# Constant sums set by set, a rearranged fill, and three weight pieces moved into the second stage

## What was changed

Constant sums run set by set, each set after its own copy; in the last sequence the first set's copy waits for its own four transposes alone. In the fill ScalarE normalises three tiles of sequence 1 and VectorE one (before, two each), and VectorE forms the first constant row by itself. The last three pieces of the first weight, rounded before by ScalarE and VectorE inside the attention, go to GpSimd after the root of the x scale. The pieces are taken in the order 0, 2, 4, 6, 1, 3, 5, 7, so that the first four hold hidden blocks 0 to 7; TensorE waits for the others at block 8 of the first group. Squares and largest values of the last sequences are reordered, and the first quantisation has one block on VectorE and three on ScalarE.

```diff
+        EARLY = 5
+        PIECE = [0, 2, 4, 6, 1, 3, 5, 7]
...
 def load_w2(q):
-    if q < PIECES - CAST:
-        sp.wait_ge(w1q_done, q + 1)
-    else:
-        sp.wait_ge(w1v_done, q - PIECES + CAST + 1)
+    sp.wait_ge(w1q_done, PIECE.index(q) + 1)
...
 # GpSimd, fill, and after the attention
-            constant_bias(0)
...
             nc.gpsimd.tensor_tensor(XROOT, XALL, half[:, 0:1], ALU.pow).then_inc(xs_pow, 1)
+            for n in range(EARLY, PIECES):
+                shift_w1(n)
+                integer_w1(n)
...
 # ScalarE
                 for g in sets:
+                    if b == B - 1 and g == 1:
+                        act.wait_ge(t_done, B + 1)
                     nc.scalar.activation(Tn_sb[:, NH * g:NH * g + NH, :], psT[:, NH * g:NH * g + NH, :],
                                          ACT.Copy).then_inc(tn_done, 1)
...
-                for i in range(NT if b > 2 else 2):
+                for i in range(NT if b > 2 else 3 if b == 1 else 2):
...
-            constant_copy(0)
...
-            for q in range(PIECES - CAST, PIECES):
-                round_w1(q)
+            squares(B - 2, range(1))
             weights_out(B - 1)
             local_out(B - 1)
-            squares(B - 2, range(NT))
+            squares(B - 2, range(1, NT))
             squares(B - 1, range(NT))
...
-            for k in (1, 3):
+            for k in range(1, NH):
                 nc.scalar.activation(ring16[:, 3, k * N:(k + 1) * N], PS[:, 2 + k, :], ACT.Copy,
                                      scale=ISX).then_inc(ya_done, 1)
...
 # VectorE
-            normalise(1, range(2, NT))
+            normalise(1, range(3, NT))
...
             scores(1)
+            constant_row(0)
             tile_statistics(2, range(2, NT))
...
             add_product(B - 2, range(NT))
-            for q in range(PIECES - CAST, PIECES):
-                integers_w1(q)
+            largest_of_tiles(B - 2, range(1))
             value_weights(B - 1)
             constant_row(B - 1)
-            largest_of_tiles(B - 2, range(2))
-            add_product(B - 1, range(1))
-            largest_of_tiles(B - 2, range(2, 3))
-            add_product(B - 1, range(1, 2))
-            largest_of_tiles(B - 2, range(3, NT))
+            largest_of_tiles(B - 2, range(1, NT))
+            add_product(B - 1, range(2))
+            dve.wait_ge(ve_done, B - 1)
+            V.reciprocal(recs[:, 0:T - 4], ve2[:, 0:T - 4]).then_inc(early_step, 1)
             add_product(B - 1, range(2, 3))
...
+            dve.wait_ge(rstd_done, B)
+            dve.wait_ge(xT_done, 1)
+            dve.wait_ge(o_done, 4 * B)
             dve.wait_ge(xs_pow, 1)
-            dve.wait_ge(rstd_done, B)
             V.tensor_scalar(ISX, XROOT, QP, QP / MIN_RANGE, ALU.mult, ALU.min).then_inc(xs_step, 1)
...
 # TensorE
-                if 2 * NH - 1 in heads:
-                    mm.then_inc(t_done, 1)
+                    if j == 2 * NH - 1 or (b == B - 1 and j == NH - 1):
+                        mm.then_inc(t_done, 1)
...
             def constant_sums(b):
-                pe.wait_ge(tn_done, 2 * b + 2)
                 pe.wait_ge(scaled, 2 * NH + 3)
                 wait(pe, x2_done, 4 * b)
-                for h in range(NH):
-                    for g in range(2):
+                for g in range(2):
+                    pe.wait_ge(tn_done, 2 * b + g + 1)
+                    for h in range(NH):
                         mm = nc.tensor.matmul(psC[:, h * P:(h + 1) * P], bvb[:, NH * g + h, :], Tn_sb[:, NH * g + h, :],
-                                              start=(g == 0), stop=(g == 1))
+                                              start=(g == 0 and h == 0), stop=(g == 1), skip_group_check=True)
...
-                lead = 3 if b == 0 else 1 if b == B - 1 else 2
+                lead = 1 if b == B - 1 else 2
...
-            pe.wait_ge(w1q_done, PIECES - CAST)
-            pe.wait_ge(w1v_done, CAST)
+            pe.wait_ge(w1q_done, NH)
...
+                    if g == 0 and h == KH // 2:
+                        pe.wait_ge(w1q_done, PIECES)
```

More of the change, by code:

```diff
@@ L114, in gated_xattn_ffn @@
         w_stage = flat[:, 2 * CH * CW:]
-        w_rounded = w_stage.bitcast(I16)
-        CAST = 3
+        EARLY = 5
+        PIECE = [0, 2, 4, 6, 1, 3, 5, 7]
         w2f = w2q[:, :].bitcast(F32)
@@ L203, in gated_xattn_ffn @@
         yf_done, x0_done = sem("yf_done"), sem("x0_done")
-        w1a_step = sem("w1a_step")
-        kc_done, ya_done, w1v_done = sem("kc_done"), sem("ya_done"), sem("w1v_done")
+        kc_done, ya_done = sem("kc_done"), sem("ya_done")
         a_done, aT_done, L_done, r_done = (sem(n) for n in ("a_done", "aT_done", "L_done", "r_done"))
@@ L254, in scalar_rows @@
         def scalar_rows(b):
-            return 2 * b + 2 if b <= 2 else 4 * b - 2
+            return 2 if b == 0 else 2 * b + 3 if b <= 2 else 4 * b - 1
         def wait(eng, semaphore, n):
@@ L393, in _ @@
                     load_w1(b)
-            for q in range(PIECES):
+            for q in PIECE:
                 load_w2(q)
@@ L491, in rstd_x @@
                     pool.wait_ge(q_done, scalar_rows(b - 1))
-                    pool.wait_ge(qv_done, 2 * min(b, 2))
+                    pool.wait_ge(qv_done, 2 if b == 1 else 3)
                 if b > 2:
@@ L529, in constant_bias @@
                 pool.wait_ge(scaled, 2 * NH + 3)
-                pool.wait_ge(copied_c, b + 1)
+                pool.wait_ge(copied_c, b)
                 nc.gpsimd.tensor_tensor(c_sb, c_sb, bpt, ALU.add).then_inc(row_done, 1)
@@ L551, in rstd_out, with shift_w1 @@
                                         ALU.pow).then_inc(rstd_done, 1)
-            def shift_w1(q):
+            def shift_w1(n):
+                q = PIECE[n]
                 pool.wait_ge(w1_step, 4 * NH + 4)
@@ L557, in shift_w1, with integer_w1 @@
                 nc.gpsimd.tensor_scalar(w, w, ISW1, MAGIC, ALU.mult, ALU.add).then_inc(w1y_done, 1)
-            def integer_w1(q):
+            def integer_w1(n):
+                q = PIECE[n]
                 w = w_stage[:, q * PW:q * PW + PW]
-                pool.wait_ge(w1y_done, q + 1)
+                pool.wait_ge(w1y_done, n + 1)
                 nc.gpsimd.tensor_scalar(w1q[:, q * PW:q * PW + PW], w, -MAGIC, 1.0, ALU.add, ALU.mult).then_inc(w1q_done, 1)
@@ L602, in _ @@
                     integer_w1(1)
-                    for q in range(2, 4):
-                        shift_w1(q)
-                        integer_w1(q)
+                    for n in range(2, 4):
+                        shift_w1(n)
+                        integer_w1(n)
                     rstd_out(b)
-                    for q in range(4, PIECES - CAST):
-                        shift_w1(q)
-                        integer_w1(q)
+                    for n in range(4, EARLY):
+                        shift_w1(n)
+                        integer_w1(n)
                 if b == B:
@@ L728, in exponentials @@
                                          accum_out=Z[:, j:j + 1]).then_inc(exp_done, 1)
[L730 to L734, removed]
             normalise(0)
@@ L776, in _ @@
             exponentials(B - 1)
-            for q in range(PIECES - CAST, PIECES):
-                round_w1(q)
+            squares(B - 2, range(1))
             weights_out(B - 1)
             local_out(B - 1)
-            squares(B - 2, range(NT))
+            squares(B - 2, range(1, NT))
             squares(B - 1, range(NT))
             nc.scalar.preload_act_table(ACT.Gelu)
-            act.wait_ge(t_done, B)
+            act.wait_ge(t_done, B + 1)
             act.wait_ge(xT_done, 1)
             act.wait_ge(xs_step, 5)
-            for k in (1, 3):
+            for k in range(1, NH):
                 nc.scalar.activation(ring16[:, 3, k * N:(k + 1) * N], PS[:, 2 + k, :], ACT.Copy,
@@ L942, in w1_max @@
                                     apply_absolute_value=True).then_inc(w1_step, 1)
-            def integers_w1(q):
-                dve.wait_ge(w1a_step, q - PIECES + CAST + 1)
-                V.tensor_copy(w1q[:, q * PW:q * PW + PW], w_rounded[:, 2 * q * PW:2 * q * PW + PW]).then_inc(w1v_done, 1)
             def w1_scale():
@@ L1071, in _ @@
             add_product(B - 1, range(3, NT))
-            dve.wait_ge(ve_done, B - 1)
-            V.reciprocal(recs[:, 0:T - 4], ve2[:, 0:T - 4]).then_inc(early_step, 1)
             largest_of_tiles(B - 1, range(1, 3))
@@ L1104, in quantise_first @@
                 yt = ring16[:, 3, 0:NH * N].rearrange("p (k n) -> p k n", k=NH)
[L1106 to L1113, removed]
-                    V.tensor_copy(xqT[:, 0, k], yt[:, k]).then_inc(x0_done, 1)
[L1116 to L1123, removed]
+                V.tensor_scalar(yt[:, 0], PS[:, 2, :], ISX, None, ALU.mult).then_inc(y_done, 4)
+                dve.wait_ge(y_done, 4)
+                V.tensor_copy(xqT[:, 0, 0], yt[:, 0]).then_inc(x0_done, 1)
+                for k in range(1, NH):
+                    dve.wait_ge(ya_done, k)
```

(7 more changed lines are left out.)

## The program it belongs to

```python
def _channel_attention(qm, km, vm, scale):      # 4 heads, attention over features
    scores = jnp.einsum('bhdn,bhen->bhde', qh, kh) * scale
    attn = jax.nn.softmax(scores, axis=-1)
    out = jnp.einsum('bhde,bhen->bhdn', attn, vh)
...
att_global = _channel_attention(q * wqg + bqg, k * wkg + bkg, v * wvg + bvg, scale)
att_local = _channel_attention(q * wql + bql, k * wkl + bkl, v * wvl + bvl, scale)
return 2.0 * (att_global + att_local) * wp + bp
...
def _qlinear(x2d, w, b):                        # one scale for the tensor, rounded to 127 steps
    xq, sx = _quant_per_tensor(x2d)
    wq, sw = _quant_per_tensor(w)
    return (jnp.matmul(xq, wq.T) + b[None, :]) * (sw * sx)
...
x = x + tanh(g_xattn) * xattn(layernorm(x), ctx, ctx, ...)
x = x + tanh(g_ffn) * qlinear(gelu(qlinear(layernorm(x), w1, b1)), w2, b2)
```

## Where the time went without the edit

| what | value |
|---|---|
| median of 3 runs | 360.6 us (360.44 to 361.57) |
| the profiled execution | 360.5 us, span 358.7 us |
| TensorE busy | 345.3 us, 96% |
| VectorE busy | 318.9 us, 89% |
| ScalarE busy | 289.4 us, 81% |
| GpSimd busy | 151.0 us, 42% |
| granted TensorE clock | 0.994 of full speed |
| chain of work that ended last | TensorE 51%, VectorE 18%, ScalarE 18%, GpSimd 7%, issue 6% |
| a load of the second weight | 512 KB, median 3.7 us from issue to landing |

### Its profile

How to read it: one execution, slowest core, us unless ns; L and a number is a source line. 1 busy time by engine, 2 the same in 40 slices (tenths; PEclk the granted TensorE clock), 3 DMA queues, 4 the chain that set the end, 5 groups by cost and what they waited for, 6 DMA issues and landing times.

```text
span 358.7 us, 6514 instructions
## 1 busy us (share of the span) xinstructions
PE 345.3 (96%) x2339; PEld 236.3 (66%) x2339; DVE 318.9 (89%) x609; ACT 289.4 (81%) x498; POOL 151.0 (42%) x173
## 2 busy tenths in 40 slices
PE   8989999999999899999999999999999999999995
PEld 2656887887877684454434444444558888888884
DVE  3598999999999979999996966988779999999996
ACT  1567889889898967888789988989799999999520
POOL 2657697797799950079727438340000000000000
PEclk9899999999999999999999999999999999999999
DMA  7999999754311464767779992300483999995126
GB/s 222 375 389 405 405 357 362 239 206 143 120 69 50 164 208 175 290 280 291 324 292 348 350 387 60 117 0 2 142 356 119 352 418 426 425 422 231 75 117 235
DMA packets 25987, 89.22 MB, mean 249 GB/s; under 512 B 2466, under 2 KB 14242, under 8 KB 17507
## 3 DMA queue, kind: packets, MB, share of 16 engines
q1 hardware_dynamic: 25296, 88.35, 64.2%
q10 hardware_dynamic: 658, 0.46, 0.5%
HBM read 57.35 MB, written 31.46 MB: 248 GB/s over the span
## 4 chain that ended last, share of the span: by engine, by line
PE 51%; DVE 18%; ACT 18%; POOL 7%; issue 6%; DVEq 0%; ACTq 0%; POOLq 0%
PE PS L1657 20%; PE PS L1612 15%; DVE hmax L1169 6%; ACT ring L824 5%; PE PS L1610 4%; ACT ring L727 4%; ACT ring L718 3%; PE PS L1386 3%; PE PS L1451 3%; PE PS L1376 3%; DVE hmax L959 2%; ACT ring L677 2%; DVE ring L1138 2%; DVE X L998 1%; ACT w1q L818 1%
## 5 line engine op out<-in xcount | busy, mean ns | idle before, releaser
L804 ACT ACTIVATE ring<-PS,bias,sc 128x512 f32<-128x512 f32 x128 | 98.8, 778 | 16.9 <-PE PS L1610 4.5
L1169 DVE TENSOR_REDUCE hmax<-ring 128x1 f32<-128x2048 f32 x30 | 66.5, 2270 | 2.8 <-ACT ring L804 2.8
L824 ACT ACTIVATE ring<-ring,sc 128x2048 int16<-128x2048 f32 x29 | 55.6, 1987 | 0.0
L1612 PE MATMUL PS<-mid,w1q 128*128 128x512 bf16 x256 | 55.4, 379 | 0.0
L1610 PE MATMUL PS<-mid,w1q 128*128 128x512 bf16 x244 | 53.7, 379 | 0.5 <-DVE mid L1156 0.5
L1612 PEld LDWEIGHTS PS<-mid,w1q 128*128 128x128 bf16 x256 | 25.0, 98 | 30.2
L1610 PEld LDWEIGHTS PS<-mid,w1q 128*128 128x128 bf16 x244 | 23.6, 98 | 28.8 <-ACT ring L804 0.9
L1657 PE MATMUL PS<-w2q,ring 128*128 128x256 f16 x336 | 39.0, 273 | 0.0
L1657 PEld LDWEIGHTS PS<-w2q,ring 128*128 128x128 f16 x336 | 32.9, 98 | 4.0
L1299 DVE SCALAR_TENSOR_TENSOR X<-PS,sc,X 128x512 f32<-128x512 f32 x48 | 35.3, 745 | 0.0
L1465 PEld LDWEIGHTS PS<-w2q,ring 128*128 128x128 f32 x256 | 29.8, 192 | 6.3 <-issue 6.3
(11 more groups left out here) (158 smaller groups left out, 632.5 us busy)
## 6 DMA issues: line engine op xcount, KB each, us to landing
spilled_hidden<-ring SPq DMA_DIRECT2D x20, 1024.0 KB, 4.5
ring<-spilled_hidden SPq DMA_DIRECT2D x20, 1024.0 KB, 8.8
ring<-in_ctxT SPq DMA_DIRECT2D x8, 1024.0 KB, 6.3
ring<-in_ctx SPq DMA_DIRECT2D x8, 896.0 KB, 8.2
X<-in_x SPq DMA_DIRECT2D x7, 1024.0 KB, 9.5
out<-X SPq DMA_DIRECT2D x7, 1024.0 KB, 8.9
ring<-in_w1T SPq DMA_DIRECT2D x4, 1024.0 KB, 12.6
ring<-in_w2T SPq DMA_DIRECT2D x8, 512.0 KB, 3.7
```

The source lines that it names most:

```text
L804: nc.scalar.activation(ring[:, s * CH + c, (h % CH) * N:(h % CH + 1) * N], PS[:, hidden_bank(s, h), :], ACT.Gelu, scale=SC1, bias=bias1[:, ...
L824: nc.scalar.activation(ring16[:, s * CH + c, 0:CW], ring[:, s * CH + c, :], ACT.Copy, scale=ISH).then_inc(hy_done, n)
L1169: V.tensor_reduce(hmax[:, bass.ds(CH * g + c, 1)], ring[:, s * CH + c, :], AX.X, ALU.max, apply_absolute_value=True).then_inc(hm_done, 1)
L1612: mm = nc.tensor.matmul(hidden.rearrange("p (i t w) -> p i t w", i=NT, t=NT), w, turned_block(g, k), start=(k == 0), stop=(k == NH - 1))
```

## Timing with the edit

Change in run time: +0.3%.

The changed kernel takes 361.66 us (median of 20 runs, 361.11 to 362.45) against 360.55 us before (20 runs, 359.55 to 361.65). The ratio is 1.003, with a 95% interval of 1.002 to 1.004: about 1.1 us slower. The profiled execution took 361.36 us, with a span of 359.6 us.

A forecast was written before the change was run, and what follows sets the result against it. The prediction took the engines' ring (13.68 us a step, TensorE busy 13.42) to bound the attention and a full TensorE the second stage; 1.0 + 0.2 + 1.2 + 0.3 = 2.7 us gave 357.8 us, between 355.9 and 360.0.

The forecast's parts named there:

- The loop of the attention: Attention steps one to four: summing set by set removes TensorE's 0.26 us wait per step, about 1.0 us in all.
- The fill: Start of the attention: GpSimd is freed, but ScalarE's third sequence waits for GpSimd's constants; counted as 0.2 us.
- The tail of the attention: Last sequence: sums end some 1.5 us sooner, 1.95 us of casts disappear, squares keep ScalarE busy; 1.2 us counted.
- the split of the constant sums: Last sequence: split signal and split sums should let the sums end some 1.5 us sooner.
- Moving semaphore waits ahead of the first quantisation: Before the first quantisation: earlier semaphore waits give perhaps 0.3 us.
- the second stage keeps TensorE full and passes these 2.7 us on: Second stage: TensorE stays full, so the summed gain of 2.7 us should reach the end.
- The doubt that the prediction stated: Second stage: GpSimd's pieces delay second-weight pieces and VectorE's maxima; TensorE stalls some 2.5 us, time near 360.4 us.
- The chance of 0.05 for a slower kernel: Whole kernel: slower was given 0.05, against faster 0.84 and within 0.3% 0.11.

## Looking back

### Why the prediction was wrong

The main cause of the slower kernel is GpSimd's rounding of the last three weight pieces right after the root of the x scale: its six passes, each one operation over 128x1024, hold up VectorE's short operations at the start of the second stage by more than the rest of the change gains. VectorE needs 8.33 us instead of 5.28 us from its first quantisation to the cast of sequence 1. Six passes of that kind put into the old kernel, on memory that nobody uses, brought it from 360.43 to 363.26 us. With the pieces given back to ScalarE and VectorE inside the attention, everything else of the change kept, the kernel took 359.19 us instead of 361.66.

The steps one by one:

- The loop of the attention, forecast at 1.0 us (four steps of 0.26 us, TensorE's wait for the copy of the turned weights): it held, in mechanism and nearly in size. TensorE's wait is gone, and of the 1.05 us by which GpSimd weights the last sequence sooner (116.40 against 117.45 us) 0.89 us come from the loop.
- The fill, forecast at 0.2 us: the other 0.16 us (35.04 against 35.20 us at ScalarE's third sequence). That this agrees is no proof, since the same event lies between 34.61 and 35.28 us in the six profiled kernels with this fill.
- The tail of the attention, forecast at 1.2 us: the x scale is written 2.27 us earlier, so 2.27 - 1.05 = 1.22 us come from there. The total fits, its parts less well, so this is in part luck: the split of the constant sums was to end them some 1.5 us sooner, and of the 1.94 us by which they end sooner (121.49 against 123.43 us) 1.05 us is the lead from the loop and the fill, so the split gave 0.89 us.
- Moving semaphore waits ahead of the first quantisation, forecast at 0.3 us, gave 2.54 - 2.27 = 0.27 us.
- The step that failed is the one that the second stage keeps TensorE full and passes these 2.7 us on: the sum had no term for what the six GpSimd passes do to VectorE. What rules the start of that stage is a chain on VectorE: first quantisation, scales and bias, quantisation of sequence 1, maxima of the second weight, and TensorE needs the results of it. The missing term is 8.33 - 5.28 = 3.05 us in this chain. The lead of 2.54 us becomes a lag of 0.51 us, TensorE is busy for 8.79 of the 10.40 us from 141.0 to 151.4 us where it was full, and the lag stays to the end: 0.53 us at VectorE's last operation. With the pieces left out and the second weight loaded early, VectorE's last operation comes 2.90 us sooner than in the old kernel (351.56 against 354.46 us), so without the passes the stage does pass the lead on.
- The doubt that the prediction stated pointed at the right GpSimd work and the wrong route. It had the passes make the loads of the second weight late, for a stall of 2.5 us. Late loads do cost, about 1.0 us when nothing else is in the way (359.74 against 358.74 us with the pieces left out), but in the changed kernel they add no more than the noise (361.66 us, against 361.47 us with early loads and passes on unused memory), since VectorE itself is later than they are. The chance of 0.05 for a slower kernel followed from missing the direct route.

The old profile held the clue. Where the first kernel casts weight pieces on VectorE, the GpSimd pass that starts 0.14 us later lasts 1.54 us, while passes of that shape otherwise last 1.11 to 1.12 us. The prediction took 1.54 us over as a pass's length and did not ask in the other direction: what does VectorE do when GpSimd is first? The old profile answers that too. At 174.93 us a VectorE cast of 128x2048 lasts 1.07 us beside scaled copies of 128x512 on GpSimd, where the same cast lasts 0.69 us with GpSimd idle.

The Trainium skill, page "SBUF — State Buffer", section "Who interferes with whom", says that VectorE and GpSimd share one port pair as an exclusive lock: a cast or scaled copy of VectorE in a two-port mode, or an operation with two inputs in SBUF beside a GpSimd operation that reads SBUF, and the GpSimd operation block each other for the whole instruction, and the first to start wins. The traces agree: after a pass had started, casts of 0.29 us lasted up to 1.13 us and a two-input product 0.89 instead of 0.16 us, and each ended within 0.15 us of the end of the pass. The Trainium skill has it in the same section that a reduction on this chip never contends. The traces agree with that too: beside four passes two maxima took 4.48 us, as without.

What stays open: of the 1.1 us in the medians the traces explain 0.5 us up to VectorE's last operation. From the end of that operation to the end of the span it is 3.37 us before (358.7 - 354.46 - 0.87) and 3.74 us after. There is a pattern in this: in the three profiled kernels in which ScalarE and VectorE round the three pieces it is 3.37 to 3.39 us, in the five others 3.74 to 4.18 us, and a 256 KB store of the result near the end lands 2.2 us after its issue in the three and 2.9 to 3.3 us in the five. No run here was about that end, each of these is one profiled execution, and the cause was not found.

### What to carry to other kernels

Before work is moved to GpSimd because it has time, look at what VectorE does in that stretch: casts, scaled copies and two-input operations with their inputs in SBUF stood still here behind a GpSimd pass, reductions did not. A chain of many short VectorE operations is a bad neighbour for long passes, as each of them can wait for most of a pass (up to 0.86 us here, behind passes of 1.05 to 1.26 us). Leave the work where it was, which gave 359.19 us here, or put the passes beside reductions. The second was tried only with passes on unused memory; the real pieces would come later still there, and with them the loads that wait for their places. Where an operation waits inside its own duration no view of waits names it: compare the length of the same operation in two stretches.

### What the runs showed of the hardware

- A VectorE operation on one number per partition took 0.89 us instead of 0.16 us beside a GpSimd pass over 128 x 1024; with the passes left out it took 0.16 us again.
- Not every operation is hit: VectorE's scaled copy out of PSUM took 0.75 us with a GpSimd pass beside it, as without, a scaling of one number per partition 0.15 us, as without, and the reductions kept their 2.2 to 2.3 us each.
- The same six passes cost 2.7 to 2.8 us at one place (363.26 against 360.43 us, and 361.47 against 358.74) and nothing that could be measured some 6 us later, beside the maxima (359.91 against 359.74 us, with late loads in both).
